# Tie matrices of a graph-layer kernel: compare and mask on VectorE in place of a mask matmul and a ScalarE threshold

### What does this kernel compute?

```python
edge_index = jnp.stack([src, dst])
h = jnp.maximum(_layernorm(x, axis=-1), 0.0)      # x: 50000 x 256 f32
# in _L0_gnn_ref(h, edge_index, edge_type, weights): N_EDGE_TYPE = 7
row, col = (edge_index[0], edge_index[1])
index = row * N_EDGE_TYPE + edge_type
gathered = x[col]
sums = jax.ops.segment_sum(gathered, index, num_segments=num_seg)
cnt = jax.ops.segment_sum(jnp.ones((index.shape[0],), x.dtype), index, num_segments=num_seg)
mean = sums / jnp.maximum(cnt, 1.0)[:, None]
return mean.reshape(n, -1) @ weights              # weights: 1792 x 256; the result is added to x
```

### What does the change do?

The equality sums are written to PSUM without the mask matmul. The operation that writes E16 moves from ScalarE to VectorE, as one compare (>= 2.5) and multiply with a 0/1 mask. On VectorE it stands at ticks 28 to 52, behind that tick's scan and remainder and ahead of its pick; on ScalarE it stood at ticks 27 to 51. The rank matmul moves from tick 29 to tick 30. The banks and waits between gram, threshold and rank are kept.

```diff
-                    (mask4[:, :, :], zeros16[:, 0:4 * EP].rearrange("p (a i) -> p a i", a=4), [[0, 4], [1, EP]], 0, -1,
-                     ALU.is_gt, -2.0)):
+                    (mask4[:, :, :], ones16[:, 0:EP].unsqueeze(1).to_broadcast([P, 4, EP]), [[0, 4], [1, EP]], 0, -1,
+                     ALU.is_gt, 0.0)):
...
+            def equal(g, m):                       # vector
+                n = NGRAM * g + m
+                bank = pT[1] if g == 0 and m % 2 else pB
+                v.wait_ge(s_gram, n + 1)
+                if n >= 4:
+                    v.wait_ge(s_rank, n - 3)
+                v.scalar_tensor_tensor(E16[:, n % 4, 0:4 * EP], bank[0:EP, 0:4 * EP], 2.5,
+                                       mask4[0:EP, :, :].rearrange("p a i -> p (a i)"), ALU.is_ge, ALU.mult).then_inc(s_eq, 1)
...
                 if 26 <= k < 26 + NSCAN:
                     remainder(g, k - 26)
+                if 28 <= k < 28 + NGRAM:
+                    equal(g, k - 28)
                 if 38 <= k < 38 + 4 * NLOOK and k % 4 == 2:
                     pick(g, (k - 38) // 4)
...
-                mm(bank[:, 0:4 * EP], ident16[0:EP, :], mask4[0:EP, :, :].rearrange("p a i -> p (a i)"), start=True, stop=False)
                 for jj in range(4):
                     j = 4 * m + jj
                     t = mm(bank[:, jj * EP:(jj + 1) * EP], ST[0:KS, j * EP:j * EP + P], ST[0:KS, j * EP:(j + 1) * EP],
-                           start=False, stop=True)
+                           start=True, stop=True)
...
-                if 29 <= k < 29 + NGRAM:
-                    rank(g, k - 29)
+                if 30 <= k < 30 + NGRAM:
+                    rank(g, k - 30)
...
-            def equal(g, m):                       # scalar
-                n = NGRAM * g + m
-                bank = pT[1] if g == 0 and m % 2 else pB
-                act.wait_ge(s_gram, n + 1)
-                if n >= 4:
-                    act.wait_ge(s_rank, n - 3)
-                act.activation(E16[:, n % 4, 0:4 * EP], bank[0:EP, 0:4 * EP], ACT.Relu, bias=negtwo[0:EP, :]
-                               ).then_inc(s_eq, 1)
...
-                if 27 <= k < 27 + NGRAM:
-                    equal(g, k - 27)
```

More of the change, by code:

```diff
@@ L100, in gnn_kernel @@
         epsc = sb("epsc", [P, 1], F32)
-        negtwo = sb("negtwo", [P, 1], F32)
         minus1 = sb("minus1", [P, 1], F32)
@@ L298, in gnn_kernel @@
         CONSTS = 13
-        INITS = 11
+        INITS = 10
         steps_all = range(-LEAD, NCH + 6)
@@ L568, in _ @@
             v.memset(restart[:, :, :], 1.0).then_inc(s_init, 1)
-            v.memset(negtwo[:, :], -2.0).then_inc(s_init, 1)
             v.memset(minus1[:, :], -1.0).then_inc(s_init, 1)
```

### What does the profiler show before the change?

One profiled execution on the slowest core, in us unless ns is written; L12 is line 12 of the kernel. 1 busy time (PEld: TensorE's weight loads), 2 busy tenths in 40 slices (PEclk: granted clock), 3 DMA queues, 4 the chain that ended last, 5 costly groups with the idle time before them and its releaser, 6 DMA issues. The chain is left out here.

```text
span 1420.1 us, 28110 instructions
## 1 busy us (share of the span) xinstructions
PE 1129.8 (80%) x8996; PEld 923.6 (65%) x8996; DVE 968.2 (68%) x2790; ACT 879.8 (62%) x1889; POOL 846.1 (60%) x828
## 2 busy tenths in 40 slices
PE   1564999698996999999484718888888888888885
PEld 1443688576785778878373606677777777777774
DVE  7688659496594956955237806777777777777774
ACT  1413877498775888788473626665665666566553
POOL 2006757576585756777573047777766676677650
PEclk9965999899998999999797858999999999999998
DMA  5132657875577656668885256988998888888982
GB/s 122 43 89 64 161 149 192 201 181 140 152 193 201 180 136 165 177 190 218 295 268 170 76 172 204 303 293 289 288 302 287 286 290 301 285 287 291 296 262 107
DMA packets 143458, 294.89 MB, mean 208 GB/s; under 512 B 28508, under 2 KB 91282, under 8 KB 142820
## 3 DMA queue, kind: packets, MB, share of 16 engines
q1 hardware_dynamic: 84194, 133.35, 30.8%
q0 software_dynamic: 45056, 108.54, 29.7%
q10 hardware_dynamic: 14066, 51.21, 9.0%
HBM read 209.99 MB, written 106.74 MB: 223 GB/s over the span
## 5 line engine op out<-in xcount | busy, mean ns | idle before, releaser
L469 POOL DMA_INDIRECT xg<-in_x_dram,gidx x416 | 450.8, 1084 | 317.6 <-DVE gidx L705 120.2
L490 POOL DMA_INDIRECT yw<-y_by_slot,wbeg_i x392 | 384.9, 982 | 211.8 <-issue 153.7
L1222 ACT ACTIVATE sel<-sel,wgt 128x128 f32<-128x128 f16 x784 | 337.1, 513 | 240.1 <-DVE wgt L859 240.1
L898 PE MATMUL pY<-W,hT 128*128 x1664 | 443.1, 390 | 13.7 <-ACT yb L1202 10.6
L898 PEld LDWEIGHTS pY<-W,hT 128*128 128x128 f32 x1664 | 292.1, 196 | 43.0 <-issue 18.8
L1188 ACT ACTIVATE h<-xg,nmr,rstd 128x256 f32<-128x256 f32 x416 | 246.6, 593 | 19.2 <-DVE nmr L747 19.2
L1025 PE MATMUL pT<-identf,h 128*128 128x128 f32 x832 | 167.8, 284 | 70.5 <-ACT hT L1195 67.3
L1202 ACT ACTIVATE yb<-pY 128x512 f32<-128x512 f32 x208 | 124.1, 597 | 113.7 <-PE pY L898 106.0
L898 PE MATMUL pT<-yw,sel 128*128 128x256 f32 x784 | 193.0, 389 | 0.1
L898 PE MATMUL pY<-yw,sel 128*128 128x256 f32 (+1 forms) x784 | 191.7, 387 | 0.0
L733 DVE BATCH_NORM_STATS2 st<-xg 128x6 f32<-128x256 f32 x416 | 163.1, 413 | 27.8 <-DMA xg<-in_x_dram,gidx 26.3
(11 more groups left out here) (183 smaller groups left out, 1452.8 us busy)
## 6 DMA issues: line engine op xcount, KB each, us to landing
y_by_slot<-yb SPq DMA_DIRECT2D x208, 258.0 KB, 3.6
xs<-in_x_dram SPq DMA_DIRECT2D x97, 512.0 KB, 6.5
out_dram<-ob ACTq DMA_DIRECT2D x97, 512.0 KB, 6.9
ST<-digits SPq DMA_DIRECT2D x4, 2734.4 KB
xg<-in_x_dram,gidx POOLq DMA_INDIRECT x416, 4.0
yw<-y_by_slot,wbeg_i POOLq DMA_INDIRECT x392, 5.2
boffb<-runs SPq DMA_DIRECT2D x1, 5684.0 KB, 28.7
dab<-runs SPq DMA_DIRECT2D x1, 5684.0 KB, 27.3
```

The costliest lines, as they stand in the source:

```text
L469: pool.indirect_dma_start(xg[:, k, :], None, x, bass.IndirectOffsetOnAxis(ap=gidx[:, c:c + 1], axis=0), bounds_check=last_node, oob_is_err ...
L490: pool.indirect_dma_start(yw[0:CAP, j, w, :, :].rearrange("p r c -> p (r c)"), None, y_dram[:, :], bass.IndirectOffsetOnAxis(ap=wbeg_i[0:C ...
L898: return pe.matmul(o, a, b, skip_group_check=True, **k)
L1222: act.activation(sel[:, s % 2, a, :], sel01[:, s % 3, :, a], ACT.Copy, scale=wgt[:, s % 2, a:a + 1]).then_inc(s_sel, 1)
```

### What were the times without the change?

| Quantity | Value |
|---|---|
| Time, median of 3 runs | 1418.48 us (1418.39 to 1419.76) |
| Profiled execution, its own time | 1421.54 us |
| Span of the profile | 1420.1 us |
| PE busy | 1129.8 us (80%) |
| DVE busy | 968.2 us (68%) |
| ACT busy | 879.8 us (62%) |
| POOL busy | 846.1 us (60%) |
| Tie thresholds on ACT (100 of them) | first starts at 51.5 us, last at 543.7 us |

### Faster or slower?

Slower: a run takes 0.74% more time than it did.

| | Before | After |
|---|---|---|
| Time, median | 1418.43 us (1416.41 to 1419.76, 4 runs) | 1430.03 us (1428.46 to 1431.04, 4 runs) |
| Ratio to before, 95% interval | | 1.0074 [1.0053, 1.0095] |
| Profiled execution, its own time | 1421.54 us | 1428.46 us |
| Span of the profile | 1420.1 us | 1427.0 us |
| PE / DVE busy | 1129.8 / 968.2 us | 1112.2 / 1030.8 us |

The kernel got 11.6 us slower by the medians; the ratio of the runs, 1.0074, makes it 10.5 us. The busy time of ScalarE fell by 57 us and that of TensorE by 18 us, and VectorE's rose by 63 us.

A forecast was written before the change was run, and what follows sets the result against it. TensorE and ScalarE were taken to bound groups 1 to 3 together, at 1.96 us per step. The sum was 1418.5 + 5.5 (group 0) + 3 x 0.3 = about 1425 us, with 1413 to 1439 us 8 times in 10.

The forecast's parts named there:

- The main cause: Group 0's ties: VectorE has 31 us to do in 26 us, on the start's only path: plus 5 to 6 us.
- The cost of the operation: The operation added to VectorE, 25 per group: 0.68 us for 500 columns, 17 us per group.
- Nothing net in groups 1 to 3: Tie stretches of groups 1 to 3: 49.6 us against 49 before; net 0 per group, give or take 3 us.
- Uneven work at the scans: Four ticks with scan, remainder, new operation and statistics take nearly 3 us; the next gram waits, about 1 us each.
- The light steps: Later steps, free of the mask and ScalarE's threshold, win back some 0.2 us each, 17 to 20 times.
- The other side: TensorE alone bounds groups 1 to 3 after the scans; each gains 4 to 5 us, about 1410 us; chance of faster 0.19.

### Why was the prediction right, and where its steps missed?

The forecast was 1425 us, slower, with VectorE's added work in the lone first group as the main term and nothing net in the other three. The kernel took 1430.03 us, 11.6 us more than before where 6.6 had been forecast.

**The main cause: right.** The compare that moved to VectorE takes 0.67 us and comes 25 times per group. Group 0 is sorted while nothing else runs, and there VectorE's busy time rose from 13.9 us in a stretch of 26 us to 29.9 us in a stretch of 33 us. Its table of indices came at 120.0 us instead of 113.1. With group 0 alone put back to the old form the kernel took 1423.0 us and the table came at 113.8 us; with the other three put back it took 1425.1 us and the table came at 119.9 us. So group 0 costs 6 to 7 us of the 11.6 by the times. In the traces some 1 us of it stood before the first tie was made. The forecast of 5 to 6 us was this term, right or slightly small.

**The cost of the operation: right.** It was estimated at 0.68 us from a VectorE operation that reads 512 columns of PSUM in 0.69 us. It measured 671 ns, no faster than ScalarE's 671. The Trainium skill, VectorE: DVE Perf Modes, section Why PSUM operands drop a tier, says that a PSUM operand of 4-byte numbers leaves VectorE at its single rate; the trace fits that, with 671 ns for 500 columns, where an operation of the last stage that touches only 16-bit numbers in SBUF took 709 ns for 1024 columns. No run changes only the place of the operand, so the cause of the difference isn't shown.

**Nothing net in groups 1 to 3: mis-sized.** The step was "net 0 per group, give or take 3 us"; measured were 0.8, 1.5 and 1.7 us, 4.0 in sum, where the sum of the forecast had 0.9. This is the term that was most too small. Part of its working was off too: the 4.9 us in which picks waited for TensorE were taken to remain, and they shrank to 1.1. A net of +1.3 each hides two large parts. With the mask matmul put back into the changed kernel, so that only the move to VectorE is left, the tables come at 122.0, 291.4, 468.9 and 634.0 us instead of 113.1, 276.8, 449.4 and 609.9. The move alone thus costs 8.9 us in group 0, with about 1.4 us that stood before its first tie, and 5.7, 4.9 and 4.6 us in the others. Taking the mask matmul away then gives back 2.0, 4.9, 3.4 and 2.9 us.

**Uneven work at the scans: right in kind, but most of the loss comes ahead of the first compare.** The forecast had VectorE's ticks of scan, remainder and compare hold up the next gram by 1 us each, four times. It left out the wait for the first compare. On the single bank the second gram, at tick 27, needs the first result; ScalarE made it at tick 27, and VectorE makes it at tick 28, behind the scans and remainders of two ticks. The timeline of the kernel after, at the start of group 1's ties (start us, us, and in brackets the idle time before and its releaser):

```profile
154.99 0.40 PE L907 MATMUL pB<-ST 124*128 124x125 f16 x4
...
157.06 1.01 DVE L633 TENSOR_TENSOR_SCAN Cp<-restart,D 112x404 f32<-112x404 f32 x1
...
158.79 0.98 DVE L633 TENSOR_TENSOR_SCAN Cp<-restart,D 112x404 f32<-112x404 f32 x1
...
160.16 0.67 DVE L666 SCALAR_TENSOR_TENSOR E<-pB,mask 125x500 f16<-125x500 f32 x1
...
160.97 0.58 PE L907 MATMUL pB<-ST 124*128 124x125 f16 x4 [4.49 <-DVE E L666]
...
161.77 1.92 PE L907 MATMUL pY<-W,hT 128*128 x4
...
162.44 0.67 DVE L666 SCALAR_TENSOR_TENSOR E<-pB,mask 125x500 f16<-125x500 f32 x1
...
165.09 0.67 DVE L666 SCALAR_TENSOR_TENSOR E<-pB,mask 125x500 f16<-125x500 f32 x1
...
166.35 1.04 PE L907 MATMUL pY<-W,hT 128*128 x4
```

TensorE stands idle for 4.49 us until the first compare is done, and the next compares follow 2.3, 2.6 and 3.0 us apart, where the first thresholds had come about 2.0 us apart. Counted from the table of the group before, the first compare of groups 1 to 3 comes 4.3, 4.3 and 3.6 us later than the first threshold did. With the tie matrices moved six ticks later, behind the scans, and the same work otherwise, each of groups 1 to 3 got 2.1 to 2.6 us faster and the kernel took 1424.4 us; group 0 didn't move. So the collision with the scans is worth 4 to 6 us of the total. TensorE's wait for the first compare stayed there, with 3.85, 2.17 and 3.90 us. What it would be with the compare at tick 27, as the threshold stood, wasn't tried.

**The light steps: right.** The forecast was 0.2 us back in each step behind the scans. These come in rounds of four, one of which has a look-up and a pick. In group 2 a round took 8.3 us before (thresholds 1.53, 2.13, 1.72 and 2.96 us apart) and 7.5 us after (compares 1.37, 1.46, 1.45 and 3.17 us apart), which is 0.2 us a step on average. The steps without a look-up gain more, since both ScalarE's threshold and the mask matmul are gone, and the step with one loses 0.2 us. So from the first compare to the last the tie matrices of groups 1 to 3 got 2.1, 2.6 and 1.7 us faster, which pays for about half of the late start.

**The other side: it didn't come.** The strongest way to a faster kernel was that VectorE's new work fits into the 15.2 us in which it waited for ScalarE, so that each of groups 1 to 3 gains 4 to 5 us. Those waits did vanish, but they lay in the later steps, while VectorE's new work is needed at the scans, where it had no idle time (busy 4.87 of the 4.90 us ahead of the first compare of group 1); and in group 0 its 13.9 us of work and the new 17 us are more than the 26 us of the stretch. The half of the change that helps is real: with the mask matmul left out (and with it the mask, so that the ranks are wrong), and the threshold left on ScalarE, the kernel took 1412.1 us, 6.6 us less than before.

### What carries over to other kernels?

Before work is moved to an engine with a low busy share, look at the ticks where it will stand. VectorE had 13.9 us of work in group 0's 26 us, and 17 us more added 6 to 7 us to the only path; in the interleaved groups it was late where the first new result was due. A removal and a move that come in one edit should be timed apart: here the removal alone was worth -6.6 us, and the move took it back and 11.6 us more. Where a consumer waits for each result on a single bank, place the producer's ticks where its engine has little other work: six ticks later was worth 4 to 6 us. Look also at how many ticks of other work stand between a consumer's first need and the result.

### What did the runs show of the hardware?

The wait for the first compare also lowered TensorE's clock. The busy time per stretch of the kernel after, around that wait (columns as in the stretches above; the granted clock is the third number from the end):

```profile
156.00:160.90 4.90, 0.47 (x3) 0.07 (x1) 4.87 (x13) 4.21 (x10) 3.98 (x4) 0.77 0.71 193
160.90:164.00 3.10, 3.03 (x15) 2.47 (x16) 3.06 (x9) 0.00 (x0) 2.49 (x3) 0.50 0.28 78
164.00:168.00 4.00, 3.39 (x17) 2.40 (x16) 3.77 (x10) 2.02 (x5) 3.08 (x4) 0.81 0.33 80
168.00:180.00 12.00, 9.62 (x105) 8.17 (x106) 9.22 (x28) 7.61 (x17) 9.26 (x10) 1.00 0.62 167
```

TensorE was busy 0.47 us of 4.9, its granted clock fell, and in the next 3.1 us it was 0.50, the 1.2 GHz level; four product matmuls took 1.92 us there and 1.04 us once the clock was back at 2.4 GHz. Before the change the clock was 1.00 all through this stretch. The Trainium skill, TensorE: Matmul & The Clock Gate, section HAM oscillation — how this bites in real kernels, describes waits for DMA between matmuls that let the clock fall, so that the work behind them starts at the half rate; the trace agrees for a wait for another engine. In the changed kernel VectorE was busy with scans in these steps as well, so not all of the 0.9 us per four matmuls need have reached the end. How much did wasn't separated, but it seems little: with the tie matrices six ticks later the clock still fell to 0.50 behind the first compare of group 1 and stayed at 1.00 in group 2, and against the changed kernel, where it was 0.50 from 160.9 to 164.0 us and from 334.4 to 338.0 us, group 1 gained 2.1 us and group 2 gained 2.6.

Another surprise: at the last table the same mask matmul was worth 6.3 us where ScalarE made the threshold (603.6 against 609.9 us), and 13.2 us where VectorE did (620.8 against 634.0). With the threshold on ScalarE, the steps without a look-up in groups 1 to 3 had come 1.53, 2.13 and 1.72 us apart; without the mask matmul they came 1.53, 1.92 and 1.72 us apart, so in two of three it was hidden. Once the threshold had left ScalarE, TensorE set their pace and the matmul showed in full, 1.67 against 1.45 us a step.
